# Loop over experts turned by half an expert, with two tiles of the last layer-2 block between the next expert's first products

## The chip, the cores and the metric

The kernel runs on one core of a Trainium2 chip. A core has TensorE (PE) for matrix products, VectorE (DVE) and ScalarE (ACT) for elementwise work, GpSimd (POOL) and SyncE (SP), here used for issuing transfers. Each has its own queue of instructions and they meet at semaphores. The metric is the device time of one execution in microseconds (us), lower is better.

## What is computed

A gated cross-attention layer (16 batches of 256 tokens, width 512) is followed by a mixture of 8 experts in which each expert picks its 1024 best tokens of 4096. The change touches the experts alone:

```python
scores = jax.nn.softmax(xt @ Wr, axis=-1)
G, idx = jax.lax.top_k(scores.T, k)                      # k = 1024 tokens for each of 8 experts
X_in = xt[idx]
h = jax.nn.gelu(jnp.einsum('ekd,edh->ekh', X_in, W1) + b1[:, None, :], approximate=False)
X_e = jnp.einsum('ekh,ehd->ekd', h, W2) + b2[:, None, :]
contrib = (G[..., None] * X_e).reshape(E * k, D)         # D = 512, hidden width 2048
out = jnp.zeros((N, D), dtype=x.dtype).at[idx.reshape(-1)].add(contrib)
```

## The kernel before

After the attention phase and a phase that ranks the tokens, `expert_phase` runs over the experts. Each float32 operand is split into a rounded part (`_hi`, by ACT) and the rest (`_lo`, by DVE), and a product is three matrix products: hi*hi, lo*hi, hi*lo.

**Layer 1** runs in 8 *pairs* of hidden blocks (`PAIRS`). With Strassen's scheme a pair takes 7 products (`product`, L1692) of 6 matrix instructions of 128x512 each, over sums of weight blocks (`w_sums`, DVE) and of token blocks (`xs`, `x_hi`, `x_lo`). They accumulate in PSUM banks 0, 1 and 2 (`ACC`): products 0 and 3 in bank 0, products 1, 4 and 5 in bank 1, products 2 and 6 in bank 2. ACT copies the first product away (`keep_first`), DVE forms the outputs in five sums (`sum_of`, L1550), ACT applies the gelu (`gelu_first`, `gelu_sum`). One result of a product has to be read by a sum before the next product of the same bank may go on.

**Layer 2** takes a hidden block of 128 per *step*: 32 steps per expert (16 for each half of the tokens), each 4 *tiles* of 128 tokens with 3 matrix instructions (`layer2_tiles`, L1732). Its results of the first token half lie in banks 4 to 7 (`R`), those of the second half in banks 0 to 3 (`Q`), the banks that layer 1 uses. Its operands `h_hi`, `h_lo`, `w2_hi`, `w2_lo` lie in rings of three buffers, freed by the semaphore `step_done` when a step's last tile is through (`slot_free`). From pair 1 on, tiles of layer-2 steps stand between the products of layer 1, so that PE has work while a sum is made. Steps 14 to 31 follow after the pairs; the last two, 30 and 31, are done tile by tile in `layer2_end` (L1753), so that each tile can be scaled while the next runs.

**The end of an expert**: ACT scales each tile of the result by the gate (`y_scale`, L1352), DVE adds the bias `b2` (`y_add`, L1558), GpSimd adds it to the output rows (`scatter`). In an expert's first pairs DVE also searches the tokens of the next expert (`find_tokens`, L1561 to L1574), and PE places them in order (`place_tokens`, L1774).

All orders are written out by hand, one function `expert` for each engine. `experts` (L1178) runs it in a hardware loop for experts 0 to 6 and once more, written out, for expert 7, which searches no tokens. The loop's compare-and-branch is at L1180. An expert of the loop begins with its pair 0 and ends, on DVE, with the four `y_add` of its second token half.

## Time and profile before

| | |
|---|---|
| median of 3 runs | 2339.82 us (2331.60 to 2342.22) |
| the profiled execution: its time, its span | 2345.22 us, 2343.1 us |
| mean granted clock of PE | 0.956 |
| busy: PE, DVE, ACT, GpSimd | 94%, 60%, 53%, 18% of the span |
| experts, from 944 us to the end | about 1400 us, 173 us per expert |

The three runs lie 0.45% apart. Start times in the rows are from the start of the span. A PE row's duration runs over the start of the next one, since matrix products are pipelined: what one costs is the distance of two starts, and brackets at a row's end give the idle time before it and what ended that. "issue" there means that the profile shows nothing that was waited for. A q behind an engine's name is its sequencer.

### The profile page before, as it was taken

What the parts mean: (1) busy time and instruction counts of PE and PEld (TensorE: products, weight loads), DVE (VectorE), ACT (ScalarE), POOL (GpSimd) and SP (SyncE); (2) the same over time, 40 slices, a digit from 0 to 9 for tenths busy, and PEclk for the clock granted to TensorE, in tenths of its full rate; (3) what the DMA queues carried; (4) which work ended last, traced back from release to release, by engine and by line L of the source; (5) the groups of instructions that cost most, each with busy time, mean ns of one, the idle gap of its engine ahead of it and who ended that gap; (6) DMA issues with size and microseconds to landing.
All of it is one profiled execution on the core that took longest, in us unless ns stands there. A gap on an engine that the chain in (4) does not pass through costs nothing.

```text
span 2343.1 us, 42611 instructions
## 1 busy us (share of the span) xinstructions
PE 2195.1 (94%) x12247; PEld 1894.1 (81%) x12247; DVE 1416.2 (60%) x3437; ACT 1245.8 (53%) x2349; POOL 414.3 (18%) x375
## 2 busy tenths in 40 slices
PE   6999999999999971899999999999999999999997
PEld 5999999999999960688788788788788788788886
DVE  3455545555545537765866866866767757757654
ACT  3566655565556620545555546546546546546543
POOL 2122322222232121002102102102102102102102
PEclk8899999999999965899999999999999999999999
DMA  4344434344333311134324424334334334334314
GB/s 155 90 118 132 122 99 117 110 124 122 111 110 113 99 66 46 52 96 114 87 94 118 96 85 120 92 95 113 92 95 114 87 95 122 78 95 122 95 47 97
DMA packets 147745, 236.28 MB, mean 101 GB/s; under 512 B 21312, under 2 KB 54224, under 8 KB 147536
## 3 DMA queue, kind: packets, MB, share of 16 engines
q1 hardware_dynamic: 132880, 199.50, 29.2%
q0 software_dynamic: 14656, 34.37, 7.7%
q8 instruction: 85, 1.39, 0.2%
q14 instruction: 124, 1.02, 0.1%
HBM read 149.77 MB, written 33.69 MB: 78 GB/s over the span
## 4 chain that ended last, share of the span: by engine, by line
PE 54%; DVE 3%; issue 2%; ACT 0%; DVEq 0%; POOL 0%; ACTq 0%; POOLq 0%
PE bank L1724 28%; PE bank L1714 24%; PE bank L1688 1%; DVE h_second L1550 1%; DVE y L1558 0%; DVE x_lo L1457 0%; PE bank L1774 0%; DVE h_lo L1526 0%; DVE h_first L1550 0%; DVE w_lo L1518 0%; POOL out_x L1233 0%; ACT y L1352 0%; ACT w_hi L1307 0%; DVE column L144 0%; DVE token L149 0%
## 5 line engine op out<-in xcount | busy, mean ns | idle before, releaser
L1724 PE MATMUL bank<-w_hi,h_hi 128*128 128x512 f32 x1024 | 401.9, 392 | 2.5 <-DVE w_lo L1518 2.4
L1724 PE MATMUL bank<-w_hi,h_lo 128*128 128x512 f32 x1024 | 399.0, 390 | 0.0
L1724 PE MATMUL bank<-w_lo,h_hi 128*128 128x512 f32 x1024 | 398.9, 390 | 0.0
L1714 PE MATMUL bank<-x_hi,w_hi 128*128 128x512 f32 x896 | 358.2, 400 | 25.5 <-DVE h_second L1550 15.3
L1714 PE MATMUL bank<-x_hi,w_lo 128*128 128x512 f32 x896 | 350.6, 391 | 0.0
L1714 PE MATMUL bank<-x_lo,w_hi 128*128 128x512 f32 x896 | 350.4, 391 | 0.0
L499 DVE CUSTOM_DVE_ANT_0 E<-bank,mask 128x128 f32<-128x128 f32 (+1 forms) x512 | 162.7, 355 | 241.0 <-PE bank L658 238.8
L473 ACT ACTIVATE ET<-bank 128x384 f32<-128x384 f32 x256 | 124.3, 486 | 217.9 <-PE bank L667 217.5
L1714 PEld LDWEIGHTS bank<-x_hi,w_hi 128*128 128x128 f32 x896 | 169.0, 189 | 75.4 <-DVE h_second L1550 28.1
L1724 PEld LDWEIGHTS bank<-w_hi,h_hi 128*128 128x128 f32 x1024 | 192.4, 188 | 43.9 <-DVE h_lo L1526 3.5
L1724 PEld LDWEIGHTS bank<-w_hi,h_lo 128*128 128x128 f32 x1024 | 192.3, 188 | 40.2
L1724 PEld LDWEIGHTS bank<-w_lo,h_hi 128*128 128x128 f32 x1024 | 192.4, 188 | 38.7
L1714 PEld LDWEIGHTS bank<-x_hi,w_lo 128*128 128x128 f32 x896 | 168.9, 189 | 36.3
L1714 PEld LDWEIGHTS bank<-x_lo,w_hi 128*128 128x128 f32 x896 | 169.3, 189 | 33.0
L1518 DVE TENSOR_TENSOR w_lo<-w_raw,w_hi 128x512 fp32r<-128x512 f32 x256 | 175.5, 686 | 17.1 <-ACT w_hi L1307 16.8
L1214 POOL COPY picks_in<-index 128x4 uint32 (+1 forms) x16 | 5.1, 321 | 935.9 <-DVE index L1583 565.5
L1307 ACT ACTIVATE w_hi<-w_raw 128x512 fp32r<-128x512 f32 x256 | 158.5, 619 | 19.1 <-DMA w_raw<-in_L_ffn_W 18.8
L1233 POOL DMA_INDIRECT out_x<-y,picks_out x64 | 120.2, 1879 | 257.5 <-DVE y L1558 235.7
L1341 ACT ACTIVATE h_second<-h_second,b 128x512 f32<-128x512 f32 x128 | 92.8, 725 | 126.3 <-DVE h_second L1550 126.0
L667 PE MATMUL bank<-ident,E 128*128 128x128 f32 x768 | 136.0, 288 | 15.9 <-ACT E L418 15.8
L1526 DVE TENSOR_TENSOR h_lo<-h_second,h_hi 128x512 fp32r<-128x512 f32 x128 | 88.4, 691 | 100.7 <-ACT h_hi L1318 99.0
L1318 ACT ACTIVATE h_hi<-h_second 128x512 fp32r<-128x512 f32 x128 | 80.9, 632 | 115.9 <-PE bank L1724 101.1
(232 smaller groups left out, 4787.7 us busy)
## 6 DMA issues: line engine op xcount, KB each, us to landing
w_raw<-in_L_ffn_W SPq DMA_DIRECT2D x256, 256.0 KB, 2.7
w_raw<-in_L_ffn_W SPq DMA_DIRECT2D x64, 512.0 KB, 4.1
K_stacked<-KT_hi SPq DMA_DIRECT2D x256, 64.0 KB, 2.2
Q_stacked<-QT_hi SPq DMA_DIRECT2D x256, 64.0 KB, 2.0
token_rows<-rows SPq DMA_DIRECT2D x16, 520.0 KB, 3.2
xin<-in_x SPq DMA_DIRECT2D x16, 512.0 KB, 3.6
cin<-in_ctx SPq DMA_DIRECT2D x16, 512.0 KB, 4.7
K_stacked<-KT_lo SPq DMA_DIRECT2D x128, 64.0 KB, 2.0
```

Source lines behind the costliest of these rows:

```text
L473: act.activation(ET[n % 2][:], PT[n % 2][:, 0:3 * P], ACT.Copy).then_inc(et_done, 1)
L499: ins = dve.tensor_tensor_reduce(out=E[e][:, lo:hi], in0=S[e][:, lo:hi], in1=mask[:, (1 - t) * P:2 * P], scale=-SCALE, scalar=-MASKED, op0 ...
L667: ins = pe.transpose(PT[n % 2][:, k * P:(k + 1) * P], E[n % 2][:, k * P:(k + 1) * P], ident[:])
L1233: pool.indirect_dma_start(out=out_rows, out_offset=bass.IndirectOffsetOnAxis(ap=picks_out[th][:, t:t + 1], axis=0), in_=y[:, t, :], in_off ...
L1307: act.activation(w2_hi[s % RING][:], raw2[s % 2][:], ACT.Copy).then_inc(w2_hi_done, 1)
L1318: act.activation(h_hi[s % RING][:], src[:] if s < HB else src, ACT.Copy).then_inc(h_hi_done, 1)
L1341: act.activation(tile, tile, ACT.Gelu, bias=b1[:, bass.ds(e, 1), m]).then_inc(h_done, 1)
L1518: dve.tensor_tensor(w2_lo[s % RING][:], raw2[s % 2][:], w2_hi[s % RING][:].bitcast(F32), ALU.subtract).then_inc(w2_ready, 1)
L1526: dve.tensor_tensor(h_lo[s % RING][:], src, h_hi[s % RING][:].bitcast(F32), ALU.subtract).then_inc(h_ready, 1)
L1550: dve.tensor_tensor(to, x, z, op).then_inc(sums, 1)
L1714: ins = pe.matmul(ACC[at][:, :], l[:, k, :], r[:, x, k, :], start=(at in OPEN and i == 0), stop=(i == 5), skip_group_check=True)
L1724: return pe.matmul((R, Q)[th][t][:, :], x[s % RING][:, cols], w[s % RING][:, :], start=(m == 0 and n == 0), stop=(m == HB - 1 and n == 2))
```

## The change

The loop body now begins with the second half of expert e (steps 14 to 31) and goes on with the first half of expert e+1 (its eight pairs). The first half of expert 0 stands ahead of the loop, the second half of expert 7 behind it. The branch back therefore stands between an expert's pair 7 and its step 14, and the end of one expert and pair 0 of the next are in the same piece of code.

In this piece the work of both is mixed. PE does tiles 0 and 1 of `layer2_end`, product 0, tile 2, products 1 to 4, tile 3, products 5 and 6. ACT does two scalings, `keep_first`, the third scaling, the high parts of the next weights, the gelu of the first output, the fourth scaling, and only then `w2_high` of step 0. DVE does the weight sums of pair 1 first, then two bias additions; the third and fourth stand further down, and `w2_low` of step 0 stands behind sum 3 (for expert 0 too). Expert 7 now runs through the loop's code for its first half and so searches and places tokens of an expert 8 that doesn't exist: `part` gets 16 columns of zeros and `index` a row for it, which nobody reads. SyncE issues the loads of the next expert's weight pairs 0 and 1 ahead of the rows of steps 18 and 19, where they stood at pairs 6 and 7.

The core of the diff (in its order: the zeros, the loop, SyncE, ACT, DVE, PE; the unchanged rounds of `second_half` are left out):

```diff
-        index = sb("index", [P, EXPERTS, TOPK // P], U32)
+        index = sb("index", [P, EXPERTS + 1, TOPK // P], U32)
...
-        part = sb("part", [P, 2, TPB, P], BF16)
+        part = sb("part", [P, 2, TPB, P + CHUNKS], BF16)
...
+            dve.memset(part[:, :, :, P:P + CHUNKS], 0.0)
...
+            expert(None, 0)
             with eng.Fori(0, LAST_E) as e:
-                expert(e, False)
-            expert(LAST_E, True)
+                expert(e, e + 1)
+            expert(LAST_E, None)
...
+                if e is not None:
+                    for s in range(HB, STEPS):
+                        if f is not None and s < HB + 2:
+                            load_pair(sp, a, raw1, w1_in, f, s - HB)
+                        if s + 2 < STEPS or f is not None:
+                            sp.wait_ge(w2_ready, STEPS * e + s + 1)
+                            sp.sem_inc(passed)
+                            load_rows(sp, a, raw2, w2_in, e + (s + 2) // STEPS, (s + 2) % STEPS)
+                if f is not None:
+                    first_half(f)
 
             experts(sp, expert)
 
@@ -1240,8 +1250,10 @@
             gather(0, 0)
             gather(0, 1)
...
                 for p in range(PAIRS):
-                    n = PAIRS * e + p
+                    n = PAIRS * f + p
+                    if p == 0 and e is not None:
+                        y_scale(e, 1, 0)
+                        y_scale(e, 1, 1)
                     keep_first(n)
+                    if p == 0 and e is not None:
+                        y_scale(e, 1, 2)
                     if p + 1 < PAIRS:
-                        w1_high(e, p + 1, 0)
-                    w2_high(e, 2 * p)
+                        w1_high(f, p + 1, 0)
+                    if p > 0:
+                        w2_high(f, 2 * p)
                     if p + 1 < PAIRS:
-                        w1_high(e, p + 1, 1)
-                    gelu_first(e, p)
-                    h_high(e, 2 * p)
-                    gelu_sum(e, p, 3, h_second[:, 2 * p + 1], 2 * p + 1)
-                    gelu_sum(e, p, 4, h_first[1][:], 2 * p + 1)
-                    h_high(e, 2 * p + 1)
-                    w2_high(e, 2 * p + 1)
-                    gelu_sum(e, p, 5, h_second[:, 2 * p], 2 * p)
+                        w1_high(f, p + 1, 1)
+                    gelu_first(f, p)
+                    if p == 0:
+                        if e is not None:
+                            y_scale(e, 1, 3)
+                        w2_high(f, 0)
...
-                for t in range(STILES):
-                    y_scale(e, 1, t)
+                if last:
+                    for t in range(STILES):
+                        y_scale(e, 1, t)
+
+            def expert(e, f):
+                if e is not None:
+                    second_half(e, f is None)
+                if f is not None:
+                    first_half(e, f)
...
                 for p in range(PAIRS):
-                    n = PAIRS * e + p
+                    n = PAIRS * f + p
                     if p + 1 < PAIRS:
-                        w1_sum(e, p + 1)
+                        w1_sum(f, p + 1)
+                    if p == 0 and e is not None:
+                        y_add(e, 1, 0)
+                        y_add(e, 1, 1)
                     sum_of(n, 1, p)
                     if p + 1 < PAIRS:
-                        w1_low(e, p + 1, 0)
-                    w2_low(e, 2 * p)
+                        w1_low(f, p + 1, 0)
+                    if p > 0:
+                        w2_low(f, 2 * p)
                     sum_of(n, 2, p)
                     sum_of(n, 3, p)
-                    h_low(e, 2 * p)
+                    if p == 0:
+                        w2_low(f, 0)
+                        if e is not None:
+                            y_add(e, 1, 2)
+                    h_low(f, 2 * p)
                     if p + 1 < PAIRS:
-                        w1_low(e, p + 1, 1)
+                        w1_low(f, p + 1, 1)
                     sum_of(n, 4, p)
                     if p == 0:
-                        gates_second(e)
-                    if not last and p < 4:
-                        find_tokens(e, 2 * p)
-                        find_tokens(e, 2 * p + 1)
-                    if not last and p == 5:
-                        found_tokens(e)
+                        if e is not None:
+                            y_add(e, 1, 3)
+                        gates_second(f)
+                    if p < 4:
+                        find_tokens(f, 2 * p)
+                        find_tokens(f, 2 * p + 1)
+                    if p == 5:
+                        found_tokens(f)
...
-            def expert(e, last):
+            def first_half(e, f):
+
                 for p in range(PAIRS):
                     before, after = 2 * p - 2, 2 * p - 1
-                    product(e, p, 0)
-                    product(e, p, 1)
-                    product(e, p, 2)
-                    if not last and 1 <= p <= 4:
-                        place_tokens(e, 2 * p - 2)
-                        place_tokens(e, 2 * p - 1)
-                    product(e, p, 3)
-                    product(e, p, 4)
+                    if p == 0 and e is not None:
+                        layer2_end(e, (0, 1))
+                    product(f, p, 0)
+                    if p == 0 and e is not None:
+                        layer2_end(e, (2,))
+                    product(f, p, 1)
+                    product(f, p, 2)
+                    if 1 <= p <= 4:
+                        place_tokens(f, 2 * p - 2)
+                        place_tokens(f, 2 * p - 1)
+                    product(f, p, 3)
+                    product(f, p, 4)
+                    if p == 0 and e is not None:
+                        layer2_end(e, (3,))
```

What stands in a row on an engine, before and after, at the three places that the prediction speaks of. Names are `out<-in`; in brackets are the semaphores waited for; REGISTER_ALU and ISA rows are the sequencer's.

ACT, pair 0 of an expert, before: behind the copy of the first product and the high part of the weights of pair 1 (in brackets of a row: the semaphores it waits for).

```order
L1304 ISA
L1305 ISA [waits w2_in0]
L1307 ACTIVATE w2_hi0<-w2_raw0 128x512 [waits layer2_step_done]
L1298 ISA
L1300 ACTIVATE w1_hi1<-w_sums 128x1024 [waits w_summed]
L1330 REGISTER_ALU
L1334 ISA [waits product_done]
L1334 ACTIVATE h_first0<-bank0,b1 128x512
L1315 ISA
L1318 ACTIVATE h_hi0<-h_first0 128x512 [waits h_done,layer2_step_done]
```

ACT, the same place in the change: from the high part of the weight sums.

```order
L1312 ACTIVATE w1_hi1<-w_sums 128x1024 [waits w_summed]
L1342 REGISTER_ALU
L1346 ISA [waits product_done]
L1346 ACTIVATE h_first0<-bank0,b1 128x512
L1360 REGISTER_ALU
L1364 ACTIVATE y<-bank3,gate1 128x512 [waits gate_set,layer2_step_done,y_clear]
L1316 ISA
L1317 ISA [waits w2_in0]
L1319 ACTIVATE w2_hi0<-w2_raw0 128x512 [waits layer2_step_done]
L1327 ISA
L1330 ACTIVATE h_hi0<-h_first0 128x512 [waits h_done,layer2_step_done]
```

`w2_hi0` was made ahead of the gelu of the first output; it now stands behind it and behind the scaling of bank 3.

DVE, pair 0, before: from the low part of the weights of pair 1 (sum 2 is the row `h_second<-bank1,first_product`).

```order
L1507 TENSOR_TENSOR w1_lo1<-w1_raw1,w1_hi1 128x512 [waits w1_hi_done]
L1509 TENSOR_TENSOR w1_lo1<-w1_raw1,w1_hi1 128x256
L1516 ISA
L1518 TENSOR_TENSOR w2_lo0<-w2_raw0,w2_hi0 128x512 [waits w2_hi_done]
L1538 REGISTER_ALU
L1550 TENSOR_TENSOR h_second<-bank1,first_product 128x512 [waits product_done]
L1541 ISA
L1550 TENSOR_TENSOR h_second<-h_second,bank2 128x512 [waits sums]
L1526 TENSOR_TENSOR h_lo0<-h_first0,h_hi0 128x512 [waits h_hi_done]
L1504 REGISTER_ALU
L1511 TENSOR_TENSOR w1_lo1<-w_sums,w1_hi1 128x1024 [waits w1_hi_done]
```

DVE, the same place in the change.

```order
L1571 REGISTER_ALU
L1583 TENSOR_TENSOR h_second<-bank1,first_product 128x512 [waits product_done]
L1574 ISA
L1583 TENSOR_TENSOR h_second<-h_second,bank2 128x512 [waits sums]
L1549 ISA
L1551 TENSOR_TENSOR w2_lo0<-w2_raw0,w2_hi0 128x512 [waits w2_hi_done]
L1589 REGISTER_ALU
L1591 SCALAR_TENSOR_TENSOR y<-b2,gate1,y 128x512 [waits y_scaled]
L1559 TENSOR_TENSOR h_lo0<-h_first0,h_hi0 128x512 [waits h_hi_done]
L1537 REGISTER_ALU
L1544 TENSOR_TENSOR w1_lo1<-w_sums,w1_hi1 128x1024 [waits w1_hi_done]
```

The row of `w2_lo0` moved from ahead of sum 2 to behind sum 3, and a bias addition follows it, ahead of `h_lo0` and the low part of the weight sums.

PE at the branch back of the loop, before: the last tile of step 31 (bank 3), the branch, product 0.

```order
L1724 MATMUL bank3<-w2_hi1,h_hi1 128x512
L1724 MATMUL bank3<-w2_lo1,h_hi1 128x512
L1724 MATMUL bank3<-w2_hi1,h_lo1 128x512
L1180 REGISTER_ALU
L1180 COMPARE_AND_BRANCH
L1714 MATMUL bank0<-x_hi,w1_hi0 128x512 [waits y_scaled,x_ready,w1_ready]
L1714 MATMUL bank0<-x_lo,w1_hi0 128x512
```

PE at the branch back in the change: the last tile of step 13 (bank 7), the branch, the first tile of step 14 (bank 4).

```order
L1778 MATMUL bank7<-w2_hi1,h_hi1 128x512
L1778 MATMUL bank7<-w2_lo1,h_hi1 128x512
L1778 MATMUL bank7<-w2_hi1,h_lo1 128x512
L1182 REGISTER_ALU
L1182 COMPARE_AND_BRANCH
L1778 MATMUL bank4<-w2_hi2,h_hi2 128x512 [waits w2_ready,h_ready]
L1778 MATMUL bank4<-w2_lo2,h_hi2 128x512
```

The branch stood between layer 2 and the next expert's first product, and stands now between two steps of layer 2.


## Rows read from the trace of the kernel before

**Rows 1.** The page, first part: busy time, share, instructions of PE.
```profile
PE 2195.1 (94%) x12247; PEld 1894.1 (81%) x12247; DVE 1416.2 (60%) x3437; ACT 1245.8 (53%) x2349; POOL 414.3 (18%) x375
```

**Rows 2.** The chain that ended last: start us, us, what; a pair without placing.
```profile
1231.42 6.80 PE bank L1714 x30
```

**Rows 3.** Waits of PE: in total us, times, longest.
```profile
PE bank L1714 <- DVE h_second L1550: 15.3, 20, 1.0
...
PE bank L1714 <- issue: 1.8, 4, 0.6
...
PE bank L1714 <- ACT y L1352: 1.3, 1, 1.3
```

**Rows 4.** Timeline of PE, experts 1 to 2: start, duration, instruction, [idle before, us].
```profile
1293.67 0.47 PE L1724 MATMUL bank<-w_hi,h_hi 128*128 128x512 f32 x1 [0.19 <-DVE w_lo L1518]
...
1298.98 0.39 PE L1724 MATMUL bank<-w_hi,h_lo 128*128 128x512 f32 x1
1299.78 0.49 PE L1714 MATMUL bank<-x_hi,w_hi 128*128 128x512 f32 x1 [0.41 <-issue]
...
1306.12 0.50 PE L1714 MATMUL bank<-x_hi,w_hi 128*128 128x512 f32 x1 [0.61 <-DVE h_second L1550]
...
1308.67 0.51 PE L1714 MATMUL bank<-x_hi,w_hi 128*128 128x512 f32 x1 [0.90 <-DVE h_second L1550]
...
1315.21 0.50 PE L1714 MATMUL bank<-x_hi,w_hi 128*128 128x512 f32 x1 [0.77 <-DVE h_second L1550]
...
1318.59 0.50 PE L1714 MATMUL bank<-x_hi,w_hi 128*128 128x512 f32 x1
```

**Rows 5.** Timeline of DVE, the same boundary.
```profile
1299.12 2.73 DVE L1558 SCALAR_TENSOR_TENSOR y<-b,gate,y 128x512 f32<-128x512 f32 x4
1303.80 0.42 DVE L1491 TENSOR_TENSOR w_sums<-w_raw 128x256 f32<-128x256 f32 x1 [1.95 <-issue]
...
1305.38 0.68 DVE L1550 TENSOR_TENSOR h_second<-first_product,bank 128x512 f32<-128x512 f32 x1
...
1311.77 0.18 DVE L1564 COPY part_now<-part 128x64 bf16 x1
...
1314.47 0.68 DVE L1550 TENSOR_TENSOR h_second<-h_second,bank 128x512 f32<-128x512 f32 x1
```

**Rows 6.** Instructions of L1180: min/median/max ns, first to last us.
```profile
L1180 PEldq COMPARE_BRANCH x7: 83/4172/4968, 1122.3 to 2161.1; - x7
```

**Rows 7.** Timeline of ACT, the same boundary.
```profile
1299.52 0.69 ACT L1352 ACTIVATE y<-bank,gate 128x512 f32<-128x512 f32 x1 [0.67 <-PE bank L1724]
1302.90 0.60 ACT L1325 ACTIVATE first_product<-bank 128x512 f32<-128x512 f32 x1 [2.70 <-PE bank L1714]
```

**Rows 8.** Timeline of PE, the last boundary: last layer-2 block, fifth product of pair 1.
```profile
2159.42 0.47 PE L1724 MATMUL bank<-w_hi,h_hi 128*128 128x512 f32 x1
...
2181.25 0.50 PE L1714 MATMUL bank<-x_hi,w_hi 128*128 128x512 f32 x1
```

**Rows 9.** Timeline of PE: placing products of pairs 2 and 3.
```profile
1332.33 0.36 PE L1774 MATMUL bank<-token,slot 128*128 128x16 bf16 x8
...
1347.64 0.36 PE L1774 MATMUL bank<-token,slot 128*128 128x16 bf16 x8
```

**Rows 10.** Timeline: `h_hi` of step 16 on ACT, first product of step 16 on PE.
```profile
1419.55 0.63 ACT L1318 ACTIVATE h_hi<-h_second 128x512 fp32r<-128x512 f32 x1 [1.15 <-PE bank L1724]
...
1424.71 0.39 PE L1724 MATMUL bank<-w_hi,h_hi 128*128 128x512 f32 x1
```

**Rows 11.** Transfers issued: KB each, us to landing.
```profile
w_raw<-in_L_ffn_W SPq DMA_DIRECT2D x64, 512.0 KB, 4.1
```

**Rows 12.** Stretches: us, busy of PE, PEld, DVE, ACT, POOL, granted clock, DMA share, GB/s.
```profile
507.00:511.00 4.00, 1.91 (x16) 1.59 (x15) 1.70 (x8) 2.28 (x6) 0.73 (x1) 1.00 0.51 138
511.00:515.00 4.00, 4.00 (x25) 4.00 (x22) 2.41 (x11) 2.54 (x7) 0.00 (x0) 0.57 0.40 98
...
1299.00:1319.00 20.00, 17.29 (x78) 12.58 (x77) 17.00 (x34) 11.00 (x18) 7.45 (x4) 1.00 0.51 86
```

More of the change, by code:

```diff
@@ L1196, in expert @@
-                    if p == 3:
-                        sp.wait_ge(y_out, 8 * e + 8)
-                        sp.sem_inc(passed)
-                        sp.dma_start(b2[:], a["L0_ffn_b2"][e].partition_broadcast(P)).then_inc(b2_in, 16)
-                for s in range(HB, STEPS):
-                    if s + 2 < STEPS or not last:
-                        sp.wait_ge(w2_ready, STEPS * e + s + 1)
-                        sp.sem_inc(passed)
-                        load_rows(sp, a, raw2, w2_in, e + (s + 2) // STEPS, (s + 2) % STEPS)
+                        sp.dma_start(b2[:], a["L0_ffn_b2"][f].partition_broadcast(P)).then_inc(b2_in, 16)
@@ L1241, in _, with expert @@
             gather(0, 1)
-            def expert(e, last):
-                if not last:
+            def expert(e, f):
+                if e is None:
+                    return
+                if f is not None:
                     pool.wait_ge(index_set, e + 1)
@@ L1664, in expert @@
                         x_low(e + 1, T4, 1, 0)
-                for t in range(STILES):
-                    y_add(e, 1, t)
+                if last:
+                    for t in range(STILES):
+                        y_add(e, 1, t)
+            def expert(e, f):
+                if e is not None:
+                    second_half(e, f is None)
+                if f is not None:
+                    first_half(e, f)
             experts(dve, expert)
@@ L1730, in layer2_wait, with layer2_tiles @@
                 pe.wait_ge(w2_ready, STEPS * e + s + 1)
-            def layer2_tiles(e, s, tiles, last=False):
+            def layer2_tiles(e, s, tiles):
                 if 0 in tiles:
@@ L1743, in layer2_tiles @@
                             pe.wait_ge(sums, 5 * PAIRS * (e + 1) + t - 2 + 5)
-                        elif not last:
+                        else:
                             pe.wait_ge(found_out, e + 1)
@@ L1751, in layer2_tiles, with layer2_end @@
                     ins.then_inc(step_done, 1)
-            def layer2_end(e):
-                layer2_wait(e, STEPS - 2)
-                layer2_wait(e, STEPS - 1)
-                for t in range(STILES):
+            def layer2_end(e, tiles):
+                if 0 in tiles:
+                    layer2_wait(e, STEPS - 2)
+                    layer2_wait(e, STEPS - 1)
+                for t in tiles:
                     for n in range(3):
@@ L1808, in expert @@
                         turn_tokens(e + 1, 1, 2 * (r - 10) + 1)
-                layer2_end(e)
+                if last:
+                    layer2_end(e, (0, 1, 2, 3))
+            def expert(e, f):
+                if e is not None:
+                    second_half(e, f is None)
+                if f is not None:
+                    first_half(e, f)
             experts(pe, expert)
```

52 lines of the change are left out of this document (33 added, 19 removed).

## The prediction, made before the changed kernel had run

> **What bounds the kernel now.** I read the page first, its busy times [rows 1]: TensorE (PE) is busy for 94% of the span. In the chain that ended last, 30 products of 128x512 take 6.80 us where nothing is in their way [rows 2], 0.227 us each; 720 of them per expert are 163 us of a period of 173 us. So only PE's idle time and what is added to its queue count. The list of waits [rows 3] says who ends that idle time in the expert phase: VectorE (DVE) at L1550, 15.3 us in 20 waits, and "issue" and one ACT row, 3.1 us in five. The timeline of PE at the change from one expert to the next [rows 4] shows where: in the first 25 us of an expert. I take this boundary (experts 1 to 2) as the sample; the other five inside the loop look like it.
>
> In [rows 4] the last layer-2 block starts at 1293.67 and the third product of pair 1 at 1315.21: 21.54 us. Behind that only 0.03 us of idle time are left until the next such block, so **this distance is what a boundary costs**. DVE decides its end: in [rows 5] it goes with few pauses from four bias additions (1299.12) through the jump back of the loop (1.95 us idle), the weight sums and the search for tokens to the sum of 1314.47, for which PE waits at 1315.21.
>
> **The jump.** PE's sequencer spends 4.2 us (median of seven) in the compare-and-branch of the loop, and 0.083 us in the one that isn't taken [rows 6]. PE's queue covers most of it: what is left is idle time of 3.1 us in five [rows 3] and 0.1 us at the sixth. ScalarE (ACT) stands still for 2.70 us there [rows 7] and DVE for 1.95 us [rows 5]. In the Trainium skill, "Runtime: NRT & Kernel Launch", Instruction fetch mechanics, a taken branch with its target outside the fetched window has to wait for a fetch; the row agrees. In the Trainium skill, "Advanced Engine Details and Errata", Control Flow Timing, a compare-and-branch takes some 108 ns; by that step 3 below would add nothing (the first rival), and [rows 6] speaks against it.
>
> **1. The six boundaries inside the loop, worked through on the sample's clock.** PE: tiles 0 and 1 of the last two steps are 12 products, 1293.67 to 1296.5. Product 0 needs ACT's scaling of tile 0, ready at about that time, and ends at 1297.9. Tile 2 and products 1, 2 and 3 are 1.36 us each, to 1303.3. Product 4 needs DVE's first sum. DVE is free of x_lo at 1299.12; the jump is gone, so the four weight sums go to 1300.7 (1303.80 to 1305.38 in [rows 5], 1.58), two bias additions at 0.68 (four are 2.73) to 1302.1, the sum to 1302.75. Product 4 goes from 1303.3 to 1304.7 without a wait, tile 3 covers sums 2 and 3 until 1306.0, and products 5 and 6 follow to 1308.8. So the stalls of 0.41, 0.61 and 0.90 us in [rows 4] all vanish.
>
> But **DVE's path gets two new pauses**. DVE is done with w1_lo at 1303.6 and can't do sum 2 before product 4 is complete and seen, 0.31 us after 1304.7 (for that latency: the last product of tile 3, 1298.98 + 0.227 = 1299.21 in [rows 4], its scaling at 1299.52 in [rows 7]). Sums 2 and 3 go from 1305.0 to 1306.5. Next stands w2_lo0, which before was done ahead of sum 2. It needs ACT's w2_hi0; that stands behind the scaling of tile 3, and tile 3 now ends at 1306.0: scaling 1306.35 to 1307.0, w2_hi0 to 1307.55, w2_lo0 from 1307.7. Behind it queue on DVE: a bias addition 0.68, h_lo 0.60, w1_lo 1.14 (ready at 1310.8), sum 4 0.60, the last bias addition 0.68, the gate copy (0.1 for its wait on that addition, 0.07), the search 2.70 (1311.77 to 1314.47 in [rows 5]) and sum 5 0.68: end 1315.5. PE waits for w1_lo from 1308.8 to 1310.9, runs two products to 1313.65, and waits for sum 5 until **1315.6**. Before it was 1315.2. What DVE gains with the jump (1.95 us) goes into pauses of 1.4 and 1.2 us. A boundary costs 0.4 us more: six times, **+2.3 us**.
>
> **2. The last boundary.** Before, expert 7 is written out behind the loop and searches no tokens, and no jump is taken: from 2159.42 to the fifth product of pair 1 at 2181.25 [rows 8] are 21.83 us. In the sample the fifth product comes 3.38 us behind the third (1318.59 less 1315.21). The change runs this boundary through the loop's code with the search: 21.93 + 3.38 = 25.31, so +3.5 us. The placing products of its pairs 2 to 4 are new too: pairs with them stand 15.31 us apart (1347.64 less 1332.33 [rows 9]), one without is 66 products, 14.96. 3 x 0.35 = 1.0. Sum **+4.5 us**. The longer index and the zeros add a memset and a wider copy in the selection phase, for which I put 0.2 us, the size of the small DVE rows [rows 5].
>
> **3. The jump at its new place.** It now stands between steps 13 and 14 of layer 2. Nobody else delays PE there, so PE's idle time counts in full, while before it was swallowed by DVE's path. PE's queue is as full as before (no wait is open there), so the same 3.2 us of idle time, and 0.16 us each for the refill (1299.78 less 1298.98 is 0.80, of it 0.227 work and 0.41 idle): **+4.2 us** for six. For ACT and DVE I looked for cover [rows 10]: ACT's jump puts h_hi of step 16 from 1419.55 to about 1421.0, its w_hi (0.6) and DVE's w_lo (0.7) follow, with latencies to 1423.1; PE reaches step 16 at 1424.71, and later with its own jump. Cost 0; the cover is 1.6 us, and jumps longer by 2 us would use it up.
>
> **4. Expert 0.** No layer 2 is there to cover anything; w2_lo0 moves behind sum 3 on the path to sum 5, which PE waits for as in the sample: 0.60 more, **+0.6 us**.
>
> **Moved at no cost.** SyncE issues the two 512 KB loads of the next expert some 20 us later, ahead of the rows of steps 18 and 19. They land in 4.1 us [rows 11], the first weight sums of that pair stand 7 steps (19 us) later, and the row of step 18 is issued after 1423, when the first of them has landed. GpSimd's scatter of an expert's second half starts up to 10 us later, and its buffer is written again only in the second half of the next expert. The tail is unchanged.
>
> Sum: 2.3 + 4.5 + 4.2 + 0.6 + 0.2 = 11.8 us. The profiled execution took 2345.2 us, so it becomes 2357; against the median of the runs, 2339.8, it is **2352 us**.
>
> **Rivals.**
> - The jump is covered at its new place: 4.2 less, 2348. For it: at one boundary only 0.1 us was idle. Against it: all six show some. 12%.
> - The clock falls. Between 1308.8 and 1315.6 PE would be idle for 2.1 and 1.95 us with 2.7 us of work between; before, the pauses were 0.9 us at most and the granted clock 1.00. In the attention phase it was 0.57 in the 4 us behind a stretch in which PE was busy for 1.91 of 4 us [rows 12]. At 0.50 (1.2 of 2.4 GHz) a product takes double; some 4 us at that level behind each of seven boundaries lose 1.9 us each, 13 in all: 2365. In the Trainium skill, "TensorE: Matmul & The Clock Gate", Part 1, the engine rests at half rate and activity releases it; the trace agrees. Against it: the sample's four pauses in 20 us did nothing. 20%.
> - Other side, **faster**: DVE's two pauses don't arise. This is decided by whether sum 2 and w2_lo0 find their inputs when DVE reaches them. Then DVE's path is 2.6 us shorter, a boundary costs 2.2 us less than before (six: 13), the last one 1.9 more, the jump 4.2, expert 0 and the memset 0.8: 6 to 7 less, 2333. For it: DVE's own work from 1299.12 to sum 5 is only 13.8 us. Against it: tile 3 comes only after product 4, and the three-deep ring makes w2_hi0 wait for tile 3. 6%.
> - The 512 KB loads collide with the fetch behind the jump: 1 us more on six jumps, 2358. 7%.
>
> **Chances.** Forecast 55%, with a range of its own of 2347 to 2357 (each boundary ±0.4 us, each jump ±0.3, and the scatter of runs). A measurement tells about 0.5% from no change, here 2351.5, so half of the forecast's chance is "same". Slower: 0.28 + 0.20 + 0.07 = 0.55; same 0.27 + 0.12 = 0.39; faster 0.06. The range 2344 to 2366 takes in the covered jump, the loads and the clock, and leaves the fast rival out.
>
> **What will show it.** Right: no stall on a DVE sum at products 4 and 5 of pair 0; waits of about 2 us for w1_lo ahead of pair 1 and 1.9 us ahead of its third product; 21.9 us from the last layer-2 block to that product; idle PE time at the loop's jump between steps 13 and 14; granted clock 1.00. Wrong: if that distance is below 21 us, step 1 is wrong on w2_lo0 or sum 2; if the granted clock falls to 0.5 behind boundaries, the second rival holds; if PE waits at step 16, the cover in step 3 is missing.

## The result, and the profile after

The changed kernel takes 2370.84 us (median of 4 runs, 2367.29 to 2374.35), the one before 2341.02 (2331.6 to 2342.33) beside it: ratio 1.0136, 95% interval 1.0105 to 1.0167. It is slower, and by more than predicted: 2352 with a range up to 2366.

The two profiled executions, 2367.29 and 2345.22 us, differ by 22 us only because the attention and selection stages, whose code is the same but for the longer index and the zeros in `part`, happened to be 11.5 us shorter in the changed one: the first transpose of tokens is at 924.80 us against 936.32. So I compare **one stretch** of one profiled execution of each kernel, from the first layer-2 matmul to the end of TensorE (PE): 1356.10 us before, 1390.34 after, **34.2 us more**. The starts of the token transposes and of the placing products cut it into parts (a "jump" is the branch back of the loop when it is taken):

| part | before | after | predicted |
|---|---|---|---|
| six stretches with the jump's new place (last placing of an expert to its next transposes, 69.71 us undisturbed) | 69.71 | in all +18.7 | +4.2 |
| six boundaries, each from the second transposes to the next expert's last placing | 85.37 | 87.11, in all +10.4 | +2.3 |
| last boundary to the end of PE | 186.04 | 191.32, +5.3 | +4.5 |

The head of the stretch, up to the first of these parts, is 0.2 us shorter.

The page of the changed kernel: PE's busy time, which answers to [rows 1], and the packets of one of the two instruction queues.

```profile
PE 2192.1 (93%) x12279; PEld 1886.3 (80%) x12279; DVE 1423.6 (60%) x3452; ACT 1243.4 (53%) x2349; POOL 417.2 (18%) x375
...
q8 instruction: 86, 1.41, 0.3%
```

Waits of PE in the changed kernel (total, times, longest), against [rows 3]:

```profile
PE bank L1768 <- DVE h_second L1583: 15.4, 10, 2.2
...
PE bank L1768 <- DVE w_lo L1544: 12.6, 7, 1.8
...
PE bank L1778 <- issue: 11.5, 6, 2.1
```

The second and the third row are new. The second is the predicted wait for w1_lo ahead of pair 1, at seven boundaries. The third is six pauses in which PE waited for nothing on record: here is the first of them, on PE's timeline, behind the fourth matmul of step 14, where the loop now begins.

```profile
1235.40 0.39 PE L1778 MATMUL bank<-w_hi,h_hi 128*128 128x512 f32 x1
1237.80 0.50 PE L1778 MATMUL bank<-w_lo,h_hi 128*128 128x512 f32 x1 [2.01 <-issue]
1238.13 0.39 PE L1778 MATMUL bank<-w_hi,h_lo 128*128 128x512 f32 x1
...
1239.14 0.63 PE L1778 MATMUL bank<-w_hi,h_lo 128*128 128x512 f32 x1
1239.57 0.63 PE L1778 MATMUL bank<-w_hi,h_hi 128*128 128x512 f32 x1
...
1242.24 0.39 PE L1778 MATMUL bank<-w_lo,h_hi 128*128 128x512 f32 x1
```

Until 1235.40 the matmuls follow each other at 0.227 us. PE did not run dry in the branch itself; the pause comes four matmuls later. Behind it the distance is 0.427 us for seven matmuls: the clock has fallen. The branch on PE's sequencer (min, median, max in ns), against [rows 6]:

```profile
L1182 PEldq COMPARE_BRANCH  x7: 83/3467/3856, 1230.8 to 2298.8; - x7
```

The boundary of experts 1 to 2 on PE, against [rows 4]: last layer-2 block, product 5 of pair 0, first and third product of pair 1.

```profile
1286.03 0.47 PE L1778 MATMUL bank<-w_hi,h_hi 128*128 128x512 f32 x1
...
1298.52 0.50 PE L1768 MATMUL bank<-x_hi,w_hi 128*128 128x512 f32 x1
...
1303.35 0.49 PE L1768 MATMUL bank<-x_hi,w_hi 128*128 128x512 f32 x1 [1.81 <-DVE w_lo L1544]
...
1308.51 0.50 PE L1768 MATMUL bank<-x_hi,w_hi 128*128 128x512 f32 x1 [2.14 <-DVE h_second L1583]
```

From the first row to the last are 22.48 us, 21.54 before. The small stalls of [rows 4] are gone and two larger ones stand in their place. DVE's timeline shows why, as the prediction had it: it stands before sum 2 and before w2_lo0, and w1_lo and sum 5 come behind those.

```profile
1297.77 0.69 DVE L1583 TENSOR_TENSOR h_second<-bank,first_product 128x512 f32<-128x512 f32 x1 [1.78 <-PE bank L1768]
...
1300.12 0.69 DVE L1551 TENSOR_TENSOR w_lo<-w_raw,w_hi 128x512 fp32r<-128x512 f32 x1 [0.82 <-ACT w_hi L1319]
...
1301.99 1.22 DVE L1544 TENSOR_TENSOR w_lo<-w_sums,w_hi 128x1024 fp32r<-128x1024 f32 x1
...
1307.79 0.68 DVE L1583 TENSOR_TENSOR h_second<-h_second,bank 128x512 f32<-128x512 f32 x1
```

Stretches of the changed kernel (columns as in [rows 12]): an early boundary, then behind the pause of step 14, and behind a later boundary.

```profile
1110.00:1130.00 20.00, 16.93 (x72) 12.90 (x70) 16.52 (x28) 9.76 (x16) 7.25 (x4) 1.00 0.47 88
1238.00:1242.00 4.00, 4.00 (x11) 3.14 (x11) 0.23 (x2) 0.82 (x2) 0.00 (x0) 0.57 0.76 240
1487.00:1491.00 4.00, 3.74 (x17) 2.70 (x18) 3.85 (x9) 3.44 (x6) 0.00 (x0) 0.58 0.63 131
```

The clock falls to its lower level behind three of the six pauses in step 14 and behind five of the seven boundaries.

### The profile page after: what moved, and what is told of

The parts are those of the page before. It is cut to its first block, busy times and chain, and to the rows that moved or that the text cites. A ratio compares the mean times of both kernels' runs of the same rounds, so it can differ in the third digit from the quotient of the medians.

```text
span 2365.3 us, 42740 instructions
## 1 busy us (share of the span) xinstructions
PE 2192.1 (93%) x12279; PEld 1886.3 (80%) x12279; DVE 1423.6 (60%) x3452; ACT 1243.4 (53%) x2349; POOL 417.2 (18%) x375
## 4 chain that ended last, share of the span: by engine, by line
PE 52%; DVE 3%; issue 2%; DMA 1%; ACT 1%; DVEq 0%; POOL 0%; ACTq 0%; SPq 0%; POOLq 0%
PE bank L1778 27%; PE bank L1768 25%; DMA w_raw<-in_L_ffn_W 1%; PE bank L1742 1%; DVE h_second L1583 1%; DVE w_lo L1551 0%; DVE h_lo L1559 0%; DVE w_lo L1544 0%; ACT h_hi L1330 0%; ACT w_hi L1319 0%; PE bank L1829 0%; DVE slot L1605 0%; DVE y L1591 0%; DVE h_first L1583 0%; POOL out_x L1243 0%
## 5 line engine op out<-in xcount | busy, mean ns | idle before, releaser
L1778 PE MATMUL bank<-w_lo,h_hi 128*128 128x512 f32 x1024 | 401.4, 392 | 11.5 <-issue 11.5
L1768 PEld LDWEIGHTS bank<-x_hi,w_hi 128*128 128x128 f32 x896 | 170.2, 190 | 83.2 <-DVE h_second L1583 21.9
```

Source lines behind the costliest of these rows:

```text
L1768: ins = pe.matmul(ACC[at][:, :], l[:, k, :], r[:, x, k, :], start=(at in OPEN and i == 0), stop=(i == 5), skip_group_check=True)
L1778: return pe.matmul((R, Q)[th][t][:, :], x[s % RING][:, cols], w[s % RING][:, :], start=(m == 0 and n == 0), stop=(m == HB - 1 and n == 2))
```

## The experiments

In the expectations and below, "the stretch" is the one from the first layer-2 matmul to PE's end, and "a boundary" the part of 85.37 us of the table (where the search is one pair later, less the 14.96 us of that pair). Ratios are to the kernel before.

### 1. The turned loop alone

```diff
-                        y_scale(e, 1, 0)
-                        y_scale(e, 1, 1)
+                        for t in range(STILES):
+                            y_scale(e, 1, t)
                     keep_first(n)
...
-                        layer2_end(e, (0, 1))
+                        layer2_end(e, (0, 1, 2, 3))
                     product(f, p, 0)
-                    if p == 0 and e is not None:
-                        layer2_end(e, (2,))
```

(On DVE all four bias additions stand ahead of the weight sums again, and w2's high and low parts at their old places.)

> The loop is turned by half an expert as in the change, the last expert searches and places too, but at the boundary the old order stands: four tiles of layer 2 together, the bias additions and gatings in a row, then the first products. Computes the reference. Both theories count the expert phase from the first transpose of tokens to the end of the span: 1406.8 us before, 1440.5 changed. Theory A (the cost lies in the jump's new place, the mixing costs little): TensorE still pauses a second time, about 2 us, four matmuls behind the loop's top in step 14, and its clock falls behind some of these pauses; these six places cost some 18 us, the search of the last expert 1, its boundary 0 to 4, while the six boundaries keep 0 to 3 us each less than before since the jump is gone from them: 1410 to 1430. Theory B (the mixing is the cost): the expert phase falls back to within 5 us of 1406.8.

Measured: ratio 1.0041 (1.0026 to 1.0057); the expert phase 1419.2 us, within theory A's range (1410 to 1430), the stretch 1369.6 us. The jump stretches are 17.8 us longer, boundaries 84.16, 1.2 us **shorter** than before. Its waits:

```profile
PE bank L1754 <- DVE h_second L1576: 14.9, 17, 1.0
PE bank L1764 <- issue: 11.8, 6, 2.7
```

So the jump's loss belongs to turning the loop and not to the mixing; and the mixing, which was to fill PE's waits, makes each boundary 2.9 us longer (87.11 less 84.16). Of these, 1.0 is the lower clock behind four of the six; the boundaries of the change without a fall take 86.12 us, 2.0 more.

### 2. The same loop, 16 instructions further on

```diff
             expert(None, 0)
+            if eng is nc.tensor:
+                for _ in range(16):
+                    eng.sem_inc(passed)
             with eng.Fori(0, LAST_E) as e:
```

> The change with 16 semaphore increments on TensorE's queue ahead of the loop, run once; the loop itself is the same, only its place in the instruction memory moves by 16. Theory A (the second pause of 1.5 to 2.2 us, 11.5 us in six, is a second fetch: the loop's top lies some ten instructions ahead of the end of a fetched piece): the pauses labelled issue in step 14 go, the branch itself takes 3.5 to 4.5 us and TensorE runs dry at it by under 1 us, the clock no longer falls there (three falls of 1.4 us), the expert phase is 13 to 17 us shorter than 1440.5: 1424 to 1428. Theory B (the second pause belongs to the jump wherever the top lies, or to the first operand of step 14): no change, 1438 to 1443, the pauses stay at the fifth matmul.

Measured: ratio 1.0057 (1.0029 to 1.0086); the stretch 1366.5 us, 23.8 less than the change (in the whole phase 1416.6, also 24 less, where theory A had 13 to 17). All jump stretches are 69.71, which is 18.7 of the 23.8; another 5.2 are in the boundaries (86.25 against 87.11), where the clock now falls at another pause, as told below. Whether that part would come again is not shown. This is the branch, and the queue that had 86 packets:

```profile
L1185 PEldq COMPARE_BRANCH  x7: 76/208/211, 1242.9 to 2286.9; - x7
```

```profile
q8 instruction: 32, 0.52, 0.1%
```

Theory A was right that the place in memory decides, and wrong on how: I expected a branch of 3.5 to 4.5 us, and it takes **0.21**. There are 54 packets less, 0.89 MB together, some 16 KB each and nine for each of six jumps. From 1230 to 2290 us, while the loop goes round, its trace has no packet of that queue: nothing is fetched again. In the change, each jump has one packet that starts 0.9 to 1.5 us into the branch and another that starts 0.7 to 1.3 us behind its end (1234.89 at the first jump), and PE goes on 2.3 to 2.9 us after the start of the latter (1237.80). The pause ends with that second fetch.

One round of the loop is 1703 instructions on PE: 784 matmuls, which run as a weight load and a matmul, and 135 others. In the Trainium skill, "Runtime: NRT & Kernel Launch", Instruction fetch mechanics, PE's instruction memory holds 2048 instructions and is refilled in pieces of 256 (16 KiB). The size of the packets agrees. The same section has a taken branch wait for a fetch whenever its target lies outside a window of two such pieces. By that this loop would be fetched at every jump, wherever it lies; the 0.21 us here speak against it, and the measurement decides.

My own estimate, worked out from the 2048 and the 256, is this rule: eight pieces are held, one of which is being refilled ahead, so that a loop that lies in seven stays and one that touches eight does not. Between the branch and the pause stand ten instructions (two of the sequencer and four matmuls of two each), so I put the loop's top ten instructions ahead of a piece's end. From there 1703 instructions touch eight pieces; 16 further, seven. Experiments 3 to 5 try this rule.

### 3. 128 instructions further

The same edit with 128.

> The change with 128 semaphore increments on TensorE's queue ahead of the loop in place of 16; the top then lies some 118 instructions into a piece of 256, and the loop of 1703 lies in eight pieces. Theory A (what counts is the number of pieces that the loop lies in; the second pause, whether the next piece is soon needed): the branch takes 3.3 to 5 us again, TensorE has under 1 us of pause at the fifth matmul of step 14, the phase lies between 1366.5 (the 16) and 1376. Theory B (any distance of the top from the end of a piece does): like the 16: the branch 0.2 us, 1366 to 1367.

Measured: ratio 1.0155 (1.0115 to 1.0195); the stretch 1386.6 us, of which 18.2 are lost at the first entry into the loop, for the 128 increments themselves (with 16 of them it was 0.01). PE is idle for 15.9 us there and its clock falls. The increments on its sequencer:

```profile
L1184 PEldq EVENT_SEMAPHORE x128: 51/51/51, 1062.9 to 1082.6; - x128
```

They stand 0.15 us apart, 19.7 us in all; 16 of them are 2.3 us, which PE's queue covers. No theory had that. With the 18.2 taken off, the stretch is 1368.4, in theory A's range. Branch:

```profile
L1185 PEldq COMPARE_BRANCH  x7: 83/3502/3781, 1256.3 to 2301.5; - x7
```

By the rule the loop touches eight pieces again, but 138 instructions are left of its first. It is fetched again, and the six jump stretches together are only 0.6 us longer. So two things are separate: whether the loop is fetched at all, and whether the **second** fetch shows. Its packet is there behind all six branches, but PE has no pause at it.

### 4. The same pause put into the kernel before

The same edit in the kernel before, with 77: by the count of instructions between the two loops' tops (536 matmuls of two and 29 others, 1101, which is 77 more than four pieces), this puts its top ten instructions ahead of a piece's end too.

> The kernel before with 77 semaphore increments on TensorE's queue ahead of the loop, so that by the count of instructions its top lies as far from the end of a piece of 256 as the change's does (ten instructions), and the loop in eight pieces. Computes the reference. Theory A (the second pause of the change comes from that place alone): TensorE now has a pause labelled issue of 0.5 to 2.2 us at the fifth matmul of pair 0 in all six, the branch takes 3.3 to 4 us; boundary 0 to 1.5 us longer than 38.9 (VectorE hides a part), before the loop 0 to 9 us for the increments themselves. Theory B (it comes from step 14, where the change's loop begins): pauses as in the kernel before, 0.4 to 0.6 us at the first product.

Measured (one run, 2352.52 us; no interval). PE's timeline at the first boundary:

```profile
1122.85 0.49 PE L1717 MATMUL bank<-x_hi,w_hi 128*128 128x512 f32 x1 [0.45 <-issue]
1123.18 0.39 PE L1717 MATMUL bank<-x_lo,w_hi 128*128 128x512 f32 x1
1123.41 0.40 PE L1717 MATMUL bank<-x_hi,w_lo 128*128 128x512 f32 x1
1125.79 0.40 PE L1717 MATMUL bank<-x_hi,w_hi 128*128 128x512 f32 x1 [1.98 <-issue]
```

A new pause of 1.71 to 2.08 us stands at all six boundaries, at the fourth matmul and not the fifth (product 0 has three instructions of the sequencer ahead of it, step 14 two). Boundaries take 87.25 us, 1.9 more than before (theory A had at most 1.5), the clock falls at two of them, and the branch keeps a median of 4.2 us (3.3 to 4 expected). It is the strongest evidence: the place was worked out from the count, and the pause came into a kernel that never had it. By the same count the kernel before has 87 instructions left in its first piece. It also settles a rival: in the change a 512 KB load is issued as the pause begins (1235.3 at the first jump). Here, at the second jump, one lands at 1298.9 and the next is issued at 1317.5, and the pause between them, which ends at 1301.78, is 2.07 us long all the same.

### 5. The kernel before, made to stay in memory

The same edit with 128, which by the same count brings its 1707 instructions into seven pieces.

> The kernel before with 128 semaphore increments on TensorE's queue ahead of the loop. Computes the reference. TensorE's loop has some 1707 instructions with the weight loads; in pieces of 256 it then lies in seven pieces and not in eight. Theory A (TensorE keeps the last eight pieces, one of them the one being fetched, so that a loop in seven is not fetched again): the branch takes 0.2 us in place of 3.9 to 5.0, the 0.4 to 0.6 us labelled issue at the boundary go, VectorE's wait for them too; phase from the first layer-2 matmul to TensorE's end 1351 to 1355 against 1356.1. Theory B (the short branch of after_pad16 has to do with where the turned loop begins in the work): the branch keeps 3.9 to 5.0 us, no change.

Measured: ratio 1.0041 (1.0020 to 1.0061); the stretch 1356.3 us.

```profile
L1183 PEldq COMPARE_BRANCH  x7: 76/208/211, 1122.4 to 2161.5; - x7
```

The branch is short as theory A had it, but the gain of 1 to 5 us does not come, boundaries stay at 85.41 us: where 0.4 to 0.6 us of "issue" stood, PE now waits up to 1.2 us for DVE's h_second. In the kernel before, DVE sets the boundary and PE's branch costs nothing. What the kernel lost, it lost to the 128 increments ahead of the loop: its first layer-2 matmul comes 8.7 us later after the first transpose.

### 6. The search for the last expert in the kernel before

```diff
-                    if not last and p < 4:
+                    if p < 4:
                         find_tokens(e, 2 * p)
```

(and likewise for the placing and the reading of the list, with the longer index of the change).

> The kernel before, with the search and the placing of tokens done for the last expert too (for an expert that does not exist; the result is not read). Computes the reference. Theory A (the last boundary was cheaper than the others only since VectorE had no search there): the last boundary's excess over the matmuls' pitch rises from 3.5 us by 1 to 3 us, the placing adds 1.05 us: the expert phase is 2 to 4 us longer than 1406.8. Theory B (it was cheaper since no jump stands there): only the placing's 1 us and the wait ahead of the last expert's boundary stays at 3.5 us, 1408.

Measured: ratio 1.0012 (0.9991 to 1.0032); the last boundary to PE's end takes 189.01 us, 3.0 more, as theory A had it. The whole phase is only 1.7 us longer (2 to 4 expected), since the other boundaries are 0.2 us shorter here. Of the change's 5.3 us 3.0 are search and placing.

### 7. The mixing with another order on DVE

```diff
                     if p == 0:
+                        w1_low(f, 1, 1)
+                        if e is not None:
+                            y_add(e, 1, 2)
                         w2_low(f, 0)
-                        if e is not None:
-                            y_add(e, 1, 2)
                     h_low(f, 2 * p)
```

(the last bias addition and the gates' copy stand at the end of the pair.)

> The change with another order on VectorE in pair 0: the second half of the weights' low parts for pair 1 (L1551 and L1544) stands ahead of the low parts of w2 and h, bias addition 2 behind it, bias addition 3 and the gates' copy behind the last low parts of the pair. Computes the reference. Theory A (VectorE's two pauses, in which it stands at w2 and h while ScalarE waits for the last tile of layer 2, set when pair 1's products start): the wait of 1.8 us ahead of pair 1 goes, that of 2.1 us ahead of its third product falls to 0 to 1.5 us, layer 2's last block to the third product of pair 1 takes 18.5 to 21 us in place of 22.5, clock falls behind boundaries go: the expert phase is 12 to 30 us shorter than 1440.5. Theory B (VectorE's sum of work in the pair is the bound, the pauses only move): the third product of pair 1 comes within 0.7 us of 22.5, the phase within 6 us of 1440.5.

Measured: ratio 1.0123 (1.0098 to 1.0148); the stretch 1379.5 us, 10.8 less than the change. Theory A expected 12 to 30 less in the whole expert phase; it came out as 9.7 there. The wait for w1_lo is gone, but all that it frees is not gained:

```profile
PE bank L1769 <- DVE h_second L1583: 22.4, 15, 1.9
```

PE waits 1.9 us ahead of the third product of pair 1, and then 1.4 us ahead of its fifth. Boundaries take 85.60 us, still 1.4 more than in the old order (84.16). DVE's work is late in both orders of the mixed form.

### 8. Turned, 16 further, old order at the boundary

Experiments 1 and 2 together.

> The turned loop with the old order at the boundary, and 16 semaphore increments on TensorE's queue ahead of the loop. Computes the reference. Counted from the first layer-2 matmul to TensorE's end: 1356.1 us before, 1369.6 turned alone, 1366.5 the change with the 16. Theory A (what the 16 took away belongs to the jump alone, and the boundary is cheaper in the old order): last place of tokens to the next transposes 69.7 in all seven, last transposes to first place 37.9, so 1351.5 to 1353, the kernel 2 to 6 us faster than before. Theory B (with the jump cheap, another wait takes its place in the turned loop): over 1356.1.

Measured: ratio 0.9970 (0.9951 to 0.9989); the stretch 1350.9 us, 0.6 below theory A's range. Jump stretches 69.71, boundaries 83.97. Turning the loop is worth something once it isn't fetched again.

### 9. The search one pair later

```diff
-                    if p < 4:
-                        find_tokens(f, 2 * p)
-                        find_tokens(f, 2 * p + 1)
-                    if p == 5:
+                    if 1 <= p <= 4:
+                        find_tokens(f, 2 * p - 2)
+                        find_tokens(f, 2 * p - 1)
+                    if p == 6:
```

(PE's placing in pairs 2 to 5.) In the kernel of experiment 8:

> As turn_pad16, and the search for the next expert's tokens one pair later: VectorE's comparisons in pairs 1 to 4 in place of 0 to 3, TensorE's placing in pairs 2 to 5, the list read in pair 6. Computes the reference. Theory A (VectorE sets the boundary, and the two comparisons in its pair 0 are part of what is late for pair 1): the wait ahead of the third product of pair 1 (0.96 us) goes, 0.5 to 1.5 us less at each of seven boundaries, of which some comes back in pair 4: 1343 to 1351 us. Theory B (its chain from product to product sets it): no change against turn_pad16 within 1.5 us.

Measured: ratio 0.9924 (0.9894 to 0.9953); the stretch 1340.6 us, 2.4 below theory A's range, boundaries 82.49, 1.5 less than in 8. PE's waits for h_second fall to half of those in experiment 1:

```profile
PE bank L1757 <- DVE h_second L1579: 7.3, 8, 1.0
```

In the kernel before, with nothing else:

> The kernel before, with the search one pair later and nothing else. Computes the reference. Theory A (VectorE's order sets the boundary in every form of the kernel): the wait of 0.77 ahead of pair 1's third product goes and some of the 0.9 before it, 0.8 to 1.6 us at each of six boundaries: 1345 to 1351 us from the first layer-2 matmul to TensorE's end against 1356.1. Theory B (the late search is worth something only in the turned form, where no jump stands at the boundary): 1354 to 1357.

Measured: ratio 0.9957 (0.9941 to 0.9974); the stretch 1349.1 us, boundaries 84.12, 1.25 less. DVE's search is part of what makes pair 1 late in both forms.

### 10. The change's order in that kernel

The change with the 16 and the later search.

> The change with the 16 increments and with the search one pair later. Computes the reference. Against turn_pad16_late (1340.6 us from the first layer-2 matmul to TensorE's end) it has the change's order at the boundary and nothing else. Theory A (the change's order costs since VectorE stands twice behind the last tile, and the search behind that makes it worse): the pause ahead of pair 1 stays at 1.8 us, the one ahead of its third product goes, boundary 0.5 to 1.5 us longer than turn_pad16_late's 51.5: 1344 to 1351. Theory B (with the search away the mixing pays what it was meant to): under 1340.6.

Measured: ratio 0.9990 (0.9976 to 1.0004); the stretch 1353.9 us, 2.9 above theory A's range. Boundaries take 84.47, 2.0 us more than 82.49. The clock falls at three of the six, each time behind the wait for w1_lo; without a fall a boundary takes 83.86 us, 1.4 more. The second wait ahead of pair 1's third product is gone, the first is untouched:

```profile
PE bank L1771 <- DVE w_lo L1547: 12.6, 7, 1.8
```

### 11. Half a tile in the gap

From the kernel of experiment 9, keep back only what fits the wait of 0.90 us:

```diff
                     product(f, p, 4)
+                    if p == 0 and e is not None:
+                        layer2_rest(e)
```

(`layer2_rest` holds the three matmuls of step 31, tile 3; its scaling stands behind `h_high(f, 0)`, its bias addition behind sum 5.)

> As turn_pad16_late, with only the last three matmuls of layer 2 (step 31 of tile 3, 0.68 us) kept back until the fifth product of pair 0 is out, where TensorE waits 0.90 us for sum 2; the last gating stands behind h_high(0) in ScalarE's pause of 1.6 us, the last bias addition behind sum 5. Computes the reference. Slot 0 of w2 and h is free before that, so nobody waits for the last tile. Theory A (work put there is worth its length as long as no other engine's order is disturbed): the wait of 0.90 falls to 0.2, 0.5 to 0.7 us less at each of seven boundaries, first layer-2 matmul to TensorE's end 1335.5 to 1337.5 us against 1340.6. Theory B (VectorE is behind all the same, the wait reappears ahead of pair 1 as with the change): 1339.5 to 1346.

Measured: ratio 0.9910 (0.9886 to 0.9934), the lowest here, though its interval overlaps that of experiment 9; the stretch 1337.2 us, boundaries 81.98. The wait fell to 0.22 us as expected, and the total of PE's waits for h_second from 7.3 to 2.5 us:

```profile
PE bank L1761 <- DVE h_second L1581: 2.5, 8, 1.0
```

## Why the prediction was wrong

**Step 3, the jump at its new place, failed.** It put 4.2 us: "PE's queue is as full as before (no wait is open there), so the same 3.2 us of idle time". It measured 18.7. The 3.2 us were idle time at the branch, and the branch costs no idle time here. What costs is the fetch of a second piece, 11.5 us in six pauses, since the loop's new top lies ten instructions ahead of a piece's end, and the clock behind three of them: those stretches are 3.9 to 4.3 us longer, the three without a fall 1.8 to 2.7. The same loop 16 instructions further on pays nothing (experiment 2). What the step left out is the loop's size and its place in instruction memory. The first rival, no cost at the jump, was right on the branch itself and wrong on the time.

**The rival on the clock**, put at 20%, came true in part: it had 13 us in all for seven boundaries, and 5.9 were lost, at four. The step that named where it would fall was right: behind the new pauses of a boundary, five times of seven. It did not have the falls in step 14. The four boundaries inside the loop with a fall take 87.34 to 87.83 us, the two without 86.33 and 85.91: 1.5 us each, 5.9 in all. That the fall costs its full length only behind the second pause is seen in experiment 2: there it comes behind the first pause, at six of seven boundaries, and the second pause shrinks from 2.1 to between 0.4 and 0.6 us, as DVE catches up. There the five boundaries with a fall, last one left aside, take 85.92 to 86.41 us, the one without a fall 86.38. In experiment 10 no second pause is left to shrink, and a fall behind the first costs 1.2 us. Why the clock falls behind one such pause and not behind another like it is not shown.

**Step 1, the six boundaries**, had its mechanism right and its size too small: +0.4 us each. Without a fall they take 0.75 more than before (86.12 less 85.37), on the prediction's own distance 22.48 against 21.54 us for the 21.9 that were forecast. PE waited 1.8 us ahead of pair 1 (2.1 forecast), 2.1 ahead of the third product (1.95), and the stalls at products 4 and 5 went. That the mixing is the loss and the turning a gain (experiment 1: 2.9 more and 1.2 less) stayed hidden in the small sum.

**Step 2, the last boundary**, was about right: 4.5 forecast, 5.3 measured. Of it 3.0 are search and placing (experiment 6), 0.3 came with turning the loop (189.28 in experiment 1) and 2.0 with the mixing. The clock falls there too, but behind the first pause, and the second shrinks to 0.56 us: this boundary takes 86.06 us, no more than those without a fall.

**Step 4, expert 0**: +0.6 forecast. From the first transpose to the first layer-2 matmul are 36.77 us, 37.37 before: no loss in all. But the turned kernels with the old order take 36.09 and 36.19 (experiments 1 and 8), so the 0.6 us for the moved w2_lo0 are seen, and 1.2 us that expert 0 gained outside the loop were missed. That gain is not sure: with the later search, the kernel before and the turned one take 34.49 and 34.42, and each of these figures is from one execution.

**The cover for ACT and DVE** in step 3 held: PE does not wait at step 16. The loads did not lengthen the branch (3.5 us against 4.2) and are not what makes the pause (experiment 4).

In sum: 18.7 for the jump, 4.5 for the boundaries without and 5.9 for the clock at four of them, 5.3 at the end make 34.4, less 0.2 at the head, against 34.2 measured. The forecast's 11.8 lacks 14.5 in the jump and some 8 in the boundaries. The medians differ by 4 us less than the stretch, which lies within the scatter of the stages ahead of it.

What stays open: why turning the loop makes a boundary 1.2 us shorter. At the boundary of experts 1 to 2 the waits of 0.41 and 0.61 us of [rows 4] are gone in experiment 1, and 0.7 us more are waited ahead of the last layer-2 block. PE's branch is not the cause (experiment 5); that ACT's 2.7 us and DVE's 1.95 us at the jump are, was argued from [rows 5, 7] and not tried. Nor was it tried to keep the clock up in the change by filling its pauses.

## What to carry to other kernels

A hardware loop on PE is worth counting before it is moved: how many instructions it has, weight loads included, and where its top lies. If it stays in instruction memory, the branch is 0.2 us; if not, 3.3 to 5.3 us, which PE's queue may cover, and a second pause of 1.5 to 2.7 us when little is left of the first piece (ten instructions; with 87 and 138 there was none). The rule of seven pieces fits all 14 kernels here, but it rests on three places of the loop's top in each of two programs, with loops of 1703 and 1707 instructions; no other length was tried. The packets of the instruction queues on the profile's page tell which it is. And where an engine is held up by a chain (here DVE's sums), work moved into the other engine's gap pays only as far as no order in the chain's queue has to change for it: three matmuls were worth 0.5 us a boundary, twelve cost 1.4 to 2.0 without the clock.

## What the runs showed of the hardware that was not expected

- A taken branch of PE's loop takes 0.208 us when the loop is still in instruction memory, against 3.3 to 5.3 us when it has to be fetched.
- Of a jump that is fetched, the second piece can cost more than the first: 1.5 to 2.7 us idle three or four matmuls behind it. In the change PE's queue had hidden the branch itself.
- Semaphore increments in a row on PE stand 0.15 us apart. 16 of them ahead of the loop cost nothing that shows, 128 of them 18.2 us in one kernel and some 9 in the other.
- The clock fell behind single pauses of 2.0 to 2.2 us in step 14 (1237.80, 1415.81, 2128.02), and did not behind one of 2.13 us at the same place (1950.12).
